# One stage for the feed-forward and the norm behind it, in the first layer of a graph network

**Profile.** The page is one execution under the profiler, slowest core; times in us unless marked ns, Lnnn a source line. Parts: engine busy times, 40 slices in busy tenths (PEclk is TensorE's granted clock), DMA queues, the critical chain, the costliest instruction groups (busy, mean ns, idle before and its releaser), DMA issues. The chain is left out here.

```text
span 11356.9 us, 136137 instructions
## 1 busy us (share of the span) xinstructions
PE 6318.3 (56%) x31451; PEld 5191.5 (46%) x31452; DVE 4698.0 (41%) x10350; ACT 1930.8 (17%) x3805; POOL 6330.3 (56%) x6482
## 2 busy tenths in 40 slices
PE   4677676776676667673334335334533633465555
PEld 3666555666545666543333333233333333345444
DVE  4444764444854444942223223222321412255555
ACT  2333123333133333040001000000000000021111
POOL 3666434666425665425664666566566566645553
PEclk7888888888888888885556657656755756687777
DMA  3444422444413444501112112111211211222221
GB/s 84 125 125 124 124 79 79 124 126 124 133 46 102 126 125 122 145 19 50 45 45 70 45 45 68 50 45 45 74 45 45 73 46 45 55 87 79 78 76 55
DMA packets 708435, 907.76 MB, mean 80 GB/s; under 512 B 148176, under 2 KB 448092, under 8 KB 708079
## 3 DMA queue, kind: packets, MB, share of 16 engines
q0 software_dynamic: 198368, 429.61, 14.8%
q1 hardware_dynamic: 487108, 432.83, 12.5%
q10 hardware_dynamic: 22730, 42.81, 1.0%
HBM read 698.56 MB, written 206.11 MB: 80 GB/s over the span
## 5 line engine op out<-in xcount | busy, mean ns | idle before, releaser
L1011 POOL DMA_INDIRECT states<-table_typed,tile_idx x2512 | 2491.1, 992 | 1440.7 <-issue 765.9
L994 POOL DMA_INDIRECT states<-table_x,src_idx x2016 | 1990.9, 988 | 1276.8 <-issue 583.3
L1098 PE MATMUL psum<-states,select 128*128 x4480 | 922.2, 382 | 1323.4 <-DVE t L1084 673.2
L1098 PEld LDWEIGHTS psum<-states,select 128*128 128x128 f32 x4480 | 843.9, 285 | 1420.6 <-issue 1419.6
L1084 DVE TENSOR_TENSOR t<-t,psum 128x128 f32 x980 | 279.8, 285 | 2766.6 <-remote 2278.5
L1478 PE MATMUL psum<-t,l_scores_spread 128*128 x4032 | 693.3, 326 | 871.7 <-issue 545.2
L1098 PE MATMUL psum<-states,l_update_select 128*128 x2688 | 518.0, 360 | 1016.7 <-issue 594.1
L1478 PEld LDWEIGHTS psum<-t,l_scores_spread 128*128 128x128 f32 x4032 | 635.3, 229 | 970.2 <-issue 954.1
L1473 PE MATMUL psum<-wt,l_scores_mixT 128*128 128x256 f32 x4032 | 1066.5, 412 | 0.0
L1438 DVE TENSOR_TENSOR states<-w,psum 128x512 f32<-128x512 f32 x504 | 346.5, 687 | 1610.3 <-issue 1289.6
L994 POOL DMA_INDIRECT l_pass_ring<-table_kv,src_idx x672 | 655.5, 975 | 577.0 <-DVE score L1644 275.6
(11 more groups left out here) (403 smaller groups left out, 9832.2 us busy)
## 6 DMA issues: line engine op xcount, KB each, us to landing
states<-in_edge_attr_dram SPq DMA_DIRECT2D x2016, 64.0 KB
rows_dram<-l_scores_values SPq DMA_DIRECT2D x504, 256.0 KB
l_values_ring<-rows_dram SPq DMA_DIRECT2D x504, 256.0 KB
states<-table_typed,tile_idx POOLq DMA_INDIRECT x2512
table_typed<-states ACTq DMA_DIRECT2D x36, 1024.0 KB
states<-table_x,src_idx POOLq DMA_INDIRECT x2016
table_x<-select SPq DMA_DIRECT2D x50, 256.0 KB
l_pass_ring<-table_kv,src_idx POOLq DMA_INDIRECT x672
```

Source lines behind the costliest of these rows:

```text
L994: pool.indirect_dma_start(out=ring[:, k % REGIONS, u, :], out_offset=None, in_=table, in_offset=at).then_inc(gathered[k % REGIONS], 16)
L1011: pool.indirect_dma_start(out=ring[:, k % TILE_RING, u, :], out_offset=None, in_=table, in_offset=at).then_inc(gathered[k % REGIONS], 16)
L1098: ins = pe.matmul(psum[:, k % 2, 0:P], picked(more, k)[:, u, :], slots[:, bass.ds(at[u], D)], start=u == 0, stop=u == GROUP - 1)
```

**Starting point.**

| quantity | value |
|---|---|
| time, median of 3 runs | 11378.91 us (11366.35 to 11386.49) |
| profiled execution: its own time | 11358.95 us |
| profiled execution: span of the trace | 11356.9 us |
| TensorE busy | 6318.3 us (56%) |
| VectorE busy | 4698.0 us (41%) |
| ScalarE busy | 1930.8 us (17%) |
| GpSimd busy | 6330.3 us (56%) |
| granted TensorE clock, mean of the span | 0.739 |
| 4909 to 4982 us (feed-forward, third round): TensorE busy, granted clock | 71.88 us of 73.00, 0.96 |
| 4982 to 5018 us (norm and the way into the update): TensorE and ScalarE busy, granted clock | 22.52 and 26.16 us of 36.00, 0.57 |
| one Sqrt of the norm on ScalarE (128x4) | about 0.30 us |

**Task.**

```python
for _ in range(T):                                    # T = 3
    att = _gat(x, src, dst, edge_attr, wq, bq, wk, bk, wv, bv)
    att = _ln(att @ w_ao.T + b_ao + x, ln1_g, ln1_b)
    inter = jax.nn.gelu(att @ w_int.T + b_int, approximate=False)
    m = _ln(inter @ w_out.T + b_out + att, ln2_g, ln2_b)
    gi = m @ w_ih.T + b_ih
    gh = h @ w_hh.T + b_hh
    ...
    h = (1.0 - z) * n + z * h
    x = _ln(h, ln3_g, ln3_b)
```

**Modification.** One stage, `transformed`, takes the place of the feed-forward and the norm of the first layer. It is unrolled over ten chunks. At step t TensorE expands chunk t, turns chunk t-1 to node-major, turns chunk t-3 back, and contracts chunk t; ScalarE runs Gelu on chunk t, normalises chunk t-2, applies gain and shift to chunk t-3 and takes the root for chunk t-1; VectorE scales chunk t-2, measures chunk t-1 and adds the residual of chunk t. PSUM is shared out as four banks for the hidden products, one for the contraction, two for the turned chunks and one for the way back. The helpers of the norm take the number of banks and a second set of semaphores. The stand-alone norm goes; the feed-forward of the last layer, the gated update and the row-making norm are as before.

```diff
-        def turn_nodes(pe, src, c, added=False, first=0):
+        def turn_nodes(pe, src, c, added=False, first=0, depth=IN, n=norms[0]):
...
-            at_least(pe, n_rows, c - (IN - 1))
+            at_least(pe, n.rows, c - (depth - 1))
...
-        def layer_norm(name, src, dst, eps, gain, shift):
-
-            BANKS = 2
...
+        def transformed(name, state, sums, function, w_in, b_in, w_out, b_out, eps, gain, shift):
+
+            K, SUM, FIRST, DEPTH = len(w_in), 4, 5, 2
+            n = norms[1]
+            with ExitStack() as tmp:
+                inner = sb(f"{name}_inner", [P, V, K, CHUNK], F32, tmp)
+                rows = select[:, 0:V, :, :]
+                with block(name, d_turned, d_mixed, d_product, d_done, *n) as b:
+                    @b.tensor
+                    def _(pe):
+                        def expand(c):
+                            for k in range(K):
+                                at_least(pe, d_mixed, (c - 1) * K + (k + 1))
+                                pe.matmul(psum[:, k, :], w_in[k], state[:, at(c)], start=True, stop=True).then_inc(d_turned, 1)
+
+                        def contract(c):
+                            at_least(pe, d_done, c)
+                            for k in range(K):
+                                pe.wait_ge(d_mixed, c * K + (k + 1))
+                                ins = pe.matmul(psum[:, SUM, :], w_out[k], inner[:, c % V, k, :], start=k == 0, stop=k == K - 1)
+                            ins.then_inc(d_product, 1)
+                        for t in range(CHUNKS + 3):
+                            if t < CHUNKS:
+                                expand(t)
+                            if 1 <= t <= CHUNKS:
+                                pe.wait_ge(d_done, t)
+                                turn_nodes(pe, sums, t - 1, first=FIRST, depth=DEPTH, n=n)
+                            if t >= 3:
+                                turn_back(pe, rows, t - 3, 1, FIRST, DEPTH, n)
+                            if t < CHUNKS:
+                                contract(t)
+
+                    @b.scalar
+                    def _(act):
+                        def bend(c):
+                            at_least(act, d_product, c - (V - 1))
+                            for k in range(K):
+                                act.wait_ge(d_turned, c * K + (k + 1))
+                                act.activation(inner[:, c % V, k, :], psum[:, k, :], function, bias=b_in[k]).then_inc(d_mixed, 1)
+                        act.wait_ge(n.eps, 1)
+                        for t in range(CHUNKS + 3):
+                            if t < CHUNKS:
+                                bend(t)
+                            if 2 <= t < CHUNKS + 2:
+                                normalise(act, rows, t - 2, ACT.Identity, FIRST, DEPTH, n)
+                            if t >= 3:
+                                keep_norm(act, state, t - 3, 1, gain, shift, first=FIRST, depth=DEPTH, n=n)
+                            if 1 <= t <= CHUNKS:
+                                root(act, t - 1, n)
+
+                    @b.vector
+                    def _(dve):
+                        def finish(c):
+                            dve.wait_ge(d_product, c + 1)
+                            dve.scalar_tensor_tensor(out=sums[:, at(c)], in0=psum[:, SUM, :], scalar=b_out, in1=state[:, at(c)],
+                                                     op0=ALU.add, op1=ALU.add).then_inc(d_done, 1)
+                        dve.memset(eps_t[:], eps).then_inc(n.eps, 1)
+                        for t in range(CHUNKS + 2):
+                            if t >= 2:
+                                scale(dve, t - 2, n)
+                            if 1 <= t <= CHUNKS:
+                                measure(dve, t - 1, FIRST, DEPTH, n)
+                            if t < CHUNKS:
+                                finish(t)
...
-            feed_forward("l0_ffn", xT, t1, ACT.Gelu, parts_of(wt, WINT, GAT_FF), [wcol("b_int", k) for k in range(GAT_FF)],
-                         parts_of(wt, WOUT, GAT_FF), wcol("b_out"))
-            layer_norm("l0_ln2", t1, xT, 1e-12, wcol("ln2_g"), wcol("ln2_b"))
+            transformed("l0_ffn", xT, t1, ACT.Gelu, parts_of(wt, WINT, GAT_FF), [wcol("b_int", k) for k in range(GAT_FF)],
+                        parts_of(wt, WOUT, GAT_FF), wcol("b_out"), 1e-12, wcol("ln2_g"), wcol("ln2_b"))
```

More of the change, by code:

```diff
@@ L12 @@
 from contextlib import ExitStack, contextmanager
+from collections import namedtuple
 from itertools import count
@@ L681, in program @@
         select = sb("select", [P, REGIONS, GROUP, P])
-        n_added, n_turned, n_measured, n_varied, n_rooted, n_inverse, n_scaled, n_rows, n_back, n_kept, n_eps = sems(
-            "state_added", "nodes_turned", "nodes_measured", "nodes_varied", "nodes_rooted", "nodes_inverse", "nodes_scaled", "nodes_normed",
-            "turned_back", "norm_kept", "norm_eps")
+        Norm = namedtuple("Norm", "turned measured varied rooted inverse scaled rows back kept eps")
+        norms = [Norm(*sems(*(f"nodes_{step}{k}" for step in Norm._fields))) for k in range(2)]
+        n_turned, n_measured, n_varied, n_rooted, n_inverse, n_scaled, n_rows, n_back, n_kept, n_eps = norms[0]
+        n_added, = sems("state_added")
         n_gain, n_gained, n_product, n_query, n_taken = sems("gain_applied", "gained_rows", "node_products", "query_taken", "product_taken")
@@ L700, in of4 @@
             return slice(4 * c, 4 * c + 4)
-        def turn_nodes(pe, src, c, added=False, first=0):
+        def turn_nodes(pe, src, c, added=False, first=0, depth=IN, n=norms[0]):
             if added:
                 pe.wait_ge(n_added, c + 1)
-            at_least(pe, n_rows, c - (IN - 1))
+            at_least(pe, n.rows, c - (depth - 1))
             for k in range(4):
-                ins = pe.transpose(psum[:, first + c % IN, k * P:(k + 1) * P], src[:, c * CHUNK + k * P:c * CHUNK + (k + 1) * P], ident[:])
-            ins.then_inc(n_turned, 1)
@@ L711, in turn_back @@
-        def turn_back(pe, rows, c, banks, first=0):
-            pe.wait_ge(n_rows, c + 1)
-            at_least(pe, n_kept, c - (banks - 1))
+                ins = pe.transpose(psum[:, first + c % depth, k * P:(k + 1) * P], src[:, c * CHUNK + k * P:c * CHUNK + (k + 1) * P], ident[:])
+            ins.then_inc(n.turned, 1)
+        def turn_back(pe, rows, c, banks, first=0, depth=IN, n=norms[0]):
+            pe.wait_ge(n.rows, c + 1)
+            at_least(pe, n.kept, c - (banks - 1))
             for k in range(4):
-                ins = pe.transpose(psum[:, first + IN + c % banks, k * P:(k + 1) * P], rows[:, c % V, k, :], ident[:])
-            ins.then_inc(n_back, 1)
@@ L719, in measure @@
-        def measure(dve, c, first=0):
-            dve.wait_ge(n_turned, c + 1)
+                ins = pe.transpose(psum[:, first + depth + c % banks, k * P:(k + 1) * P], rows[:, c % V, k, :], ident[:])
+            ins.then_inc(n.back, 1)
+        def measure(dve, c, first=0, depth=IN, n=norms[0]):
+            dve.wait_ge(n.turned, c + 1)
             for k in range(4):
-                ins = dve.bn_stats(stat[:, 4 * c + k, :], psum[:, first + c % IN, k * P:(k + 1) * P])
-            ins.then_inc(n_measured, 1)
-            dve.wait_ge(n_measured, c + 1)
+                ins = dve.bn_stats(stat[:, 4 * c + k, :], psum[:, first + c % depth, k * P:(k + 1) * P])
+            ins.then_inc(n.measured, 1)
+            dve.wait_ge(n.measured, c + 1)
@@ L726, in measure @@
             for k in range(4):
                 ins = dve.bn_aggr(moment[:, 4 * c + k, :], stat[:, 4 * c + k, :])
[L728 to L734, removed]
-            dve.scalar_tensor_tensor(out=offset[:, of4(c)], in0=moment[:, of4(c), 0], scalar=-1.0, in1=std[:, of4(c)],
-                                     op0=ALU.mult, op1=ALU.mult).then_inc(n_scaled, 1)
@@ L738, in root, with scale @@
[L738 to L746, removed]
+            ins.then_inc(n.varied, 1)
+        def scale(dve, c, n=norms[0]):
+            dve.wait_ge(n.rooted, c + 1)
+            dve.reciprocal(std[:, of4(c)], std[:, of4(c)]).then_inc(n.inverse, 1)
+            dve.wait_ge(n.inverse, c + 1)
+            dve.scalar_tensor_tensor(out=offset[:, of4(c)], in0=moment[:, of4(c), 0], scalar=-1.0, in1=std[:, of4(c)],
+                                     op0=ALU.mult, op1=ALU.mult).then_inc(n.scaled, 1)
@@ L747, in normalise, with root @@
+        def root(act, c, n=norms[0]):
+            act.wait_ge(n.varied, c + 1)
+            act.activation(std[:, of4(c)], moment[:, of4(c), 1], ACT.Sqrt, bias=eps_t[:], scale=1.0).then_inc(n.rooted, 1)
+        def normalise(act, rows, c, function, first=0, depth=IN, n=norms[0]):
+            act.wait_ge(n.scaled, c + 1)
+            at_least(act, n.back, c - (V - 1))
             for k in range(4):
-                ins = act.activation(rows[:, c % V, k, :], psum[:, first + c % IN, k * P:(k + 1) * P], function,
```

(15 more changed lines are left out.)

**After the run.** New time over old: 0.9955, so close to no change.

The kernel takes 11326.1 us (median; 11316.34 to 11335.03 in 6 runs) against 11377.5 us before (11366.35 to 11386.49 in 6 runs). The ratio is 0.9955 with a 95% interval of 0.9943 to 0.9968: 51 us less, by the interval 36 to 65 us.

What follows compares the result with a forecast made beforehand. TensorE bounds the feed-forward and ScalarE the norm; merged, both are nearly level. Nine steps of 8.3 us plus about 12 us save 10 to 11 us a round, some 33 us with a warmer update: 11345 us, range 11318 to 11371.

Steps and rivals of the forecast that it cites:

- The step: Merged stage: 8.1 us of TensorE work against 7.9 of ScalarE, about 8.3 us for each chunk, waits included.
- two sets of four transposes at 0.60 us: Merged stage, TensorE: turning chunks adds two sets at 0.60 us each to 6.86 us of products, 8.1 us.
- ScalarE's two table loads a step: Merged stage, ScalarE: alternating Gelu and Sqrt pays two loads of 1.28 us, raising 5.35 us to 7.9 us.
- The start: Beginning of the feed-forward, third round: the first contraction starts at 4916.64, as before.
- TensorE in the norm before: Separate norm of the old kernel, about 34 us: bound by ScalarE, with TensorE mostly idle.
- The tail: Last contraction, add, measure, root, two normalisings and the turn back: about 12 us, the stage ending near 5003.
- A warmer start of the update: Gated update behind the stage: starts slightly warmer, counted with the stage's gain in some 33 us over three rounds.
- The side on which it could have failed: Merged stage: TensorE's clock about 0.6 instead of 0.96, some 12 us per chunk, kernel about 11460 us; slower: 0.07.
- The milder one: Merged stage, ScalarE: a third table load, for normalising after Gelu, about 8.8 us per chunk, gain some 15 us.

**Why the prediction was right, and which term was mis-sized.**

Forecast was a gain of 33 us, to 11345 us within 11318 to 11371, because the norm's work would hide in ten steps, one for each chunk, that keep TensorE and ScalarE busy for almost the same time. Measured were 51 us less, 11326.1 us. Direction and mechanism held; the step was sized too long, and the warmer start of the update that was counted in did not show.

- **Main cause.** Nearly all of the 51 us come from the norm's work running under the products of other chunks. On a second chip, and with one small addition in the edge work of both, the changed kernel took 11345.94 us and the same kernel with that overlap taken out 11391.94; the kernel before took 11396.64 there. The stage (feed-forward and norm of the third round) went from 86.8 back to 101.7 us, against 102.6 in the kernel before. Unrolling and the saved border between blocks account for the remaining 1 us a round.
- **The step, forecast at 8.3 us: the mis-sized term.** It measured 7.74 us. The sum for TensorE took two sets of four transposes at 0.60 us, the length of their records; from start to start they took 0.44 and 0.43. The rest was an allowance of about 0.25 us for waits, and TensorE had none: it was busy for 46.00 of 46.00 us in the steady steps, those in which every part of the work runs. The first two steps, in which nothing is turned back yet, took only 7.3 us. From the first contraction (4890.76) to the last (4959.57) after took 68.8 us where nine steps of 8.3 make 74.7: 5.9 us a round, 18 us in all. Of the forecast's 33 us some 31 were the stage's, and with 18 more that makes 49; the stages show 48 in three rounds. The 3 us left up to the measured 51 are less than the runs can tell.
- **ScalarE's two table loads a step, forecast to bring it to 7.9 us, nearly level with TensorE.** They came, 48 more loads in the kernel, and ScalarE's step without its one wait was 7.39 us, since back-to-back operations overlap (four Gelu took 2.42 us, not four times 0.69). With the loads gone (Relu in Gelu's place) the kernel took 11346.89 us against 11345.94: they are hidden. They are not far from showing: four more normalising operations a step, 1.37 us, made the step 8.80 us, the stage 97.0 us and the kernel 11386.85 us.
- **The start, forecast as before, held.** From the first expansion to the first contraction the three rounds took 6.25, 5.33 and 6.28 us, in the kernel before 6.24, 5.85 and 5.66. Gelu's first table load, which used to run at once, now comes only behind a wait of 2.43 us for the first product, but that is not what TensorE's start hangs on: with Relu, and so with no load there, it took 6.30 us. In the third round the granted clock of this stretch was 0.55, before 0.62.
- **TensorE in the norm before, taken as mostly idle.** That reading was wrong, though no term of the sum hangs on it: over the norm before TensorE was busy for 19.41 of 32.60 us, at a granted clock of 0.59. The same 20 sets of four transposes cost 0.43 to 0.44 us each in the merged steps, some 9 us in all. That ScalarE was the one that bound the norm holds: it was busy for 24.88 of these 32.60 us, and more than half of the rest is the end of its wait for the first chunk (4981.00 to 4985.32).
- **The tail, from the last contraction to the end of the stage, forecast at about 12 us**, took 11.7 us (4959.57 to 4971.30).
- **A warmer start of the update, forecast to add a little.** In the third round the update's first gate came 7.35 us after its table load (4971.56 to 4978.91), before 7.36 us. Nothing was gained there.
- **The side on which it could have failed, TensorE's clock.** The case to fear was a fall to about 0.6, with TensorE stopping for ScalarE in every step. The granted clock was 1.00 in the steady steps, and TensorE never paused in them. With the normalising done twice it did stop, 0.82 us by its records in each step of 8.80, and the clock was 1.00 there too (busy for 39.90 of 44.00 us): stops of that size did not bring it down. The milder one, a third load for the normalising behind Gelu, did not come either: the rows show normalising right behind Gelu with no load between.

In the run with the normalising done twice, ScalarE has no wait in its steps, and a switch of its table can be read off: the root ended at 4951.81, the load ran from 4951.82 and Gelu from 4953.12, 1.30 us in all. The Trainium skill, "ScalarE: Activation LUTs", section "What ACT_TABLE_LOAD costs", gives a load of about 1283 ns and a drain of about 1380 ns beside it, 2.66 us for a switch to another set. The load agrees (1283 ns), the drain does not show here. By that figure of the Trainium skill ScalarE's step would be an estimated 10.1 us and would set the pace; the measured step was 7.74.

The Trainium skill, "ScalarE: Activation LUTs", section "Table sets: the hidden batching unit", advises to batch calls by table set. Here undoing such a batch was right: the two loads of a step lie under TensorE's work, and taking them out changed nothing (11346.89 us against 11345.94).

**What to carry to other kernels.**

Two neighbouring stages that are bound by different engines can be worth running as one. Here the step was then the larger of the two engines' sums, 7.74 us for TensorE against 7.39 for ScalarE, and both can be worked out beforehand from the rows of the separate stages. Take such sums from start to start of back-to-back rows, since record lengths overlap and overstate them. Take them also at the clock that the merged stage will have: in the norm of before, at a granted clock of 0.50, four transposes took 0.86 us from start to start (4989.82 to 4990.68), in the merged steps, at 1.00, half of that. Work that one must add, table loads here, is free up to the slack of its engine, so work out that slack first: here it was 0.35 us of 7.74, and of 1.37 us that were added on top 1.06 showed in the step.

**What was not expected of the hardware.**

A switch of ScalarE's table between two busy stretches took 1.30 us in all, the 1.283 us of the load and next to nothing around it. TensorE was granted its full clock (1.00, the level of 2.4 GHz) through 46 us of steps that mix long products with short transposes without a gap, and even through 44 us of steps with a stop of 0.82 us in each. In a stage of their own, with stops of 0.28 to 4.15 us between them, the same transposes had 0.50 from 4988.00 to 5013.60, the level of 1.2 GHz.
